# Second attention's preparation in sets on POOL inside the two attentions, and the second batch's query groups in rising order

## The chip, the core and the metric

The kernel is one program on one core of a Trainium2 chip. The metric is the device time of one execution in microseconds. Lower is better. Engines are named as the profile names them: PE (TensorE), PEld (its weight loads), DVE (VectorE), ACT (ScalarE), POOL (GpSimd), SP (SyncE, which here only issues DMAs).

## The reference, cut to what matters

A small vision tower on two images (B = 2) of 64 x 64 pixels with 64 channels. A class token is put ahead, so a batch has N = 4097 tokens of 64 values.

```python
h = tok(x)                                   # convolutions, then the class token
h = h + attn0(layernorm(h))                  # first attention, all keys, one head of 64
h = h + ffn(layernorm(h))                    # has the second attention in it, below
h = h + ssm(layernorm(h))
h = h + moe(layernorm(h))

def ffn(x):                                  # x = layernorm(h)
    g = rmsnorm(x, ln1_w)
    q, k, v = g @ wq.T, g @ wk.T, g @ wv.T   # 4 query heads, 2 key/value heads of 16
    q, k = rope(q), rope(k)
    att = softmax(causal(q @ k.T / 4))
    x = x + (att @ v) @ wo.T
    return x + top2_of_8_experts(rmsnorm(x, ln2_w))
```

## The kernel before

Tokens lie on 128 partitions in NT = 33 tiles of 128 per batch, TT = 66 in all (the last tile of a batch holds one token). Each engine has its own instruction stream and order; semaphores tie them. The stages that matter here follow each other:

**First attention ("A").** The queries of a batch are cut into AG = 9 groups of QG = 456 columns, so there are AGT = 18 groups, index `gi`, the first nine of batch 0. A group has SEG = 8 segments of two score products and their exponentials each. In a segment PE makes scores (L2087), two or three products for the maxima of the next group (L2096, read by DVE L2404), and the value products of the segment before (L2106). Three pairs of PSUM banks go round among scores and maxima, bank 6 collects the values, and bank 7 is taken in turn by the transposes of shifted queries (`shifted`, L2119) and of finished groups (`back`, L2129).

**Preparation of the second attention.** It begins when the last row of the first attention is added (semaphore `a_o`). DVE scales and splits the weights, normalises all tokens twice (layernorm, then rmsnorm: `layer_norm`, `square_sums`), and splits each value into three bfloat16 parts (`split_x`). PE transposes these strings (L285), multiplies them by the split weights (`project`, L389), ACT copies both. Then DVE rotates q and k (rope, L808 to L813) and splits them into strings of six parts (L821 to L830), PE turns them head by head (`heads`, L595), ACT copies them into QB and KB (L715).

**Second attention ("B"), `b_pe`, `b_act`, `b_dve`, `b_pool`.** Again 18 groups of 456 query columns, but causal: group g needs only its first KTG[g] key tiles, 4 for g = 0 up to 33 for g = 8. One (group, key tile) is a step; there are 330. A step is 4 score products on PE (L623, one per head), 4 exponentials on ACT (L732), 4 value products (L654, two steps later), and, on steps at the diagonal, a mask on POOL (L774). Row maxima of the coming groups are found ahead: a unit of maxima is two products of PE (L635, with a mask L639 on the diagonal) into one of two pairs of banks, and one reduction of DVE (L840). There are 612 units. `plan_b` hands them to the steps: for each step it takes the steepest demand of any group still to come, rounded up, and `quota` holds the result. When a group's maxima are complete, `prep` splits them, turns them (L663), and SP sends them by DMA as three more rows of the queries. `back` returns a finished group (L672). `prep` and `back` take a place in the same two-slot round as the maxima:

```python
def slot(n):
    if n >= 2:
        pe.wait_ge(*slot_free[n - 2])
    return slot_bank(n)
```

The order of the groups is `order`: batch 0 rising, batch 1 falling, so that the second batch begins with 33 steps a group and ends with 4. POOL does in A nothing, and in B two fills and the 82 masks.

After B come the experts ("f"), the state space stage and the last experts; no line of theirs changes except that `OF` is now the same memory as a buffer of B.

Of the kernel before, what the change touches and what calls it, by code (L numbers as in the profile page):

```python
# [7 lines left out]
F32 = mybir.dt.float32  # L8
# [34 lines left out]
def tower(nc, I, out):  # L43
# [10 lines left out]
    with ctx:  # L54
# [26 lines left out]
        epsc = sb("epsc", [P, 2])  # L81

        xstr = A0[:, :].rearrange("p (t n) -> p t n", n=256)
        W = A1[:, :].rearrange("p (w n) -> p w n", w=2)
# [82 lines left out]
        KT = A1[:, 0:2 * B * 17 * P].bitcast(F32).rearrange("p (b r n) -> p b r n", b=B, n=P)  # L167
        XH = A1[:, 2 * B * 17 * P:].bitcast(F16).rearrange("p (b n) -> p b n", b=B)
# [17 lines left out]
        ol = a_place([P, 4, D])  # L186
        OT = sb("OT", [P, GW])
        a_m = sem("a_projection_matrix")
# [87 lines left out]
        def transposes(pe, c, ready, done, freed, strings=None):  # L276

            pe.wait_ge(ready, c + 1)
            pe.wait_ge(c_id, 1)
            with pe.Fori(*CHUNKS[c]) as i:  # L280
                for h in range(2):
                    pe.wait_ge(freed, i * 2 + h + 1)
                    for w in range(2):
                        for u in range(TPG):
                            ins = nc.tensor.transpose(bank16(6 + h)[:, (w * TPG + u) * P:(w * TPG + u + 1) * P],  # L285
                                                      (xstr if strings is None else strings)[:, bass.ds((i * 2 + h) * TPG + u, 1),
                                                                                             w * P:(w + 1) * P],
                                                      ident16[:, :])
                    ins.then_inc(done, 1)

        def stack_copies(act, c, done, freed, dst):

            if c == 0:
                act.sem_inc(freed, 2)
            with act.Fori(*CHUNKS[c]) as i:
                for h in range(2):
                    act.wait_ge(done, i * 2 + h + 1)
                    nc.scalar.copy(dst[:, :, bass.ds((i * 2 + h) * GW, GW)],
                                   bank16(6 + h)[:, 0:2 * GW].rearrange("p (w n) -> p w n", w=2)).then_inc(freed, 1)

# [8 lines left out]
        NORM_A, NORM_B, NORM_B2, NORM_F, NORM_S, NORM_G = range(6)  # L309
# [34 lines left out]
        def split_x(dve, count, src, res, ready, strings=None, first=None):  # L344

            ch = lambda ins: link(dve, ln_ch, count, ins)
            for c, (lo, hi) in enumerate(CHUNKS):
                tl = slice(2 * TPG * lo, 2 * TPG * hi)
                if first is not None:
                    first(ch, tl)  # L350
                s = (xstr if strings is None else strings).rearrange("p t (a n) -> p t a n", n=D)[:, tl, :, :]
                x, r = src[:, tl, :], res[:, tl, :]
                ch(nc.vector.tensor_copy(s[:, :, 0, :], x))
                ch(nc.vector.tensor_copy(s[:, :, 3, :], s[:, :, 0, :]))
                ch(nc.vector.tensor_tensor(r, x, s[:, :, 0, :], ALU.subtract))
                ch(nc.vector.tensor_copy(s[:, :, 1, :], r))
                ch(nc.vector.tensor_tensor(r, r, s[:, :, 1, :], ALU.subtract))
                nc.vector.tensor_copy(s[:, :, 2, :], r).then_inc(ready, 1)
                dve.wait_ge(ready, c + 1)

# [4 lines left out]

        def rms(ch, tl):

            ch(nc.vector.tensor_tensor(Q2[:, tl, :], XN[:, tl, :], b3(stat[:, 3, tl], D), ALU.mult))

        def split_w(dve, s, count, w, st, ready, value):  # L370

            ch = lambda ins: link(dve, s, count, ins)
            ch(nc.vector.tensor_copy(st[:, 0, :], w))
            ch(nc.vector.tensor_copy(st[0:D, 1, :], st[0:D, 0, :]))
            ch(nc.vector.tensor_tensor(w, w, st[:, 0, :], ALU.subtract))
            ch(nc.vector.tensor_copy(st[:, 2, :], w))
            ch(nc.vector.tensor_tensor(w, w, st[:, 2, :], ALU.subtract))
            nc.vector.tensor_copy(st[D:P, 1, :], w[D:P, :]).then_inc(ready, 1)
            dve.wait_ge(ready, value)

        def project(pe, c, stacks, n, done, freed):

            with pe.Fori(*CHUNKS[c]) as i:
                for h in range(2):
                    pe.wait_ge(freed, i * 2 + h + 1)
                    for u in range(TPG):
                        tile = bass.ds((i * 2 + h) * GW + u * P, P)
                        for k, w in enumerate((0, 1, 0)):
                            ins = nc.tensor.matmul(PS[:, 4 + h, u * n:(u + 1) * n], W[:, w, tile], stacks[:, k, :],  # L389
                                                   start=(k == 0), stop=(k == 2))  # L390
                    ins.then_inc(done, 1)
# [2179 lines left out]
```

## Time and profile before

| | us |
|---|---|
| three runs | 2929.13, 2938.12, 2939.49 |
| median | 2938.12 |
| the profiled execution | 2935.39 |
| its span, first to last instruction | 2933.6 |
| outside the span | 1.8 |

| engine | busy in the span |
|---|---|
| PE | 2487.6 us, 85% |
| DVE | 2013.9 us, 69% |
| ACT | 1337.6 us, 46% |
| POOL | 279.1 us, 10% |

Times in the trace are microseconds from the first instruction. The program has stages with different limits, so the shares of the whole span say little about a change in one of them; the windows and the timeline of a stage do. PEclk is the granted clock of TensorE in parts of 2.4 GHz.

### The profile page before, as it was taken

How to read it: one execution, taken by the hardware profiler on the slowest of the kernel's cores; microseconds unless marked ns; L12 is line 12 of the kernel's file. 1: busy time of each engine (PE TensorE's matmuls, PEld its weight loads, DVE VectorE, ACT ScalarE, POOL GpSimd, SP SyncE). 2: the span in 40 equal slices, each digit the busy share in tenths (PEclk: the TensorE clock that was granted, in tenths of full speed). 3: DMA queues.
4: the chain of work that ended last, by engine and by line, in shares of the span. 5: the costliest groups of instructions: out<-in, count | busy, mean ns of one | idle time of the engine just before them, and what ended most of it. 6: DMA issues, size and time to landing. Idle time of an engine off the chain costs nothing.

```text
span 2933.6 us, 36846 instructions
## 1 busy us (share of the span) xinstructions
PE 2487.6 (85%) x13558; PEld 947.8 (32%) x13561; DVE 2013.9 (69%) x2884; ACT 1337.6 (46%) x2458; POOL 279.1 (10%) x308
## 2 busy tenths in 40 slices
PE   4359999999993658889999999998699985659999
PEld 1033333333332442223332333336233322243333
DVE  7495556655537768888888886553687878764555
ACT  3144443444443443456666667884333332133333
POOL 5600000000000100000000000004600002400000
PEclk8679999999995557999999999996899995669999
DMA  1200000000000000000000000000000000000000
GB/s 41 58 1 0 1 1 1 1 1 1 1 1 6 0 1 1 1 1 1 1 1 1 1 1 2 1 2 26 1 1 1 1 11 15 1 1 6 8 8 10
DMA packets 21714, 15.84 MB, mean 5 GB/s; under 512 B 19092, under 2 KB 20140, under 8 KB 21292
## 3 DMA queue, kind: packets, MB, share of 16 engines
q1 hardware_dynamic: 21548, 13.61, 1.6%
q8 instruction: 106, 1.74, 0.2%
q14 instruction: 60, 0.49, 0.1%
HBM read 9.21 MB, written 4.19 MB: 5 GB/s over the span
## 4 chain that ended last, share of the span: by engine, by line
PE 66%; DVE 21%; ACT 4%; issue 4%; POOL 3%; SPq 1%; DMA 1%; DVEq 0%; POOLq 0%; ACTq 0%; PEldq 0%
PE PS L654 8%; PE PS L623 8%; PE PS L2106 7%; PE PS L2087 7%; PE PS L635 7%; PE PS L1890 5%; DVE b_chunk_maxima L840 5%; PE PS L1157 5%; PE PS L1901 4%; DVE A L2404 3%; PE PS L2096 3%; PE PS L1181 3%; POOL A L2289 3%; PE PS L924 1%; DVE A L1321 1%
## 5 line engine op out<-in xcount | busy, mean ns | idle before, releaser
L840 DVE TENSOR_REDUCE b_chunk_maxima<-PS 128x2 f32<-128x1024 f32 (+3 forms) x612 | 668.8, 1133 | 186.3 <-PE PS L635 136.7
L732 ACT ACTIVATE A<-PS 128x456 f32<-128x456 f32 (+11 forms) x1320 | 579.8, 520 | 291.4 <-PE PS L623 290.2
L2404 DVE TENSOR_REDUCE A<-PS 128x1 f32<-128x1024 f32 x264 | 309.4, 1219 | 242.1 <-PE PS L2096 241.5
L2247 ACT ACTIVATE A<-PS 128x912 f32<-128x912 f32 x288 | 252.8, 928 | 334.7 <-PE PS L2087 334.7
L635 PE MATMUL PS<-A 96*128 96x512 bf16 (+3 forms) x1224 | 361.9, 375 | 28.9 <-DVE b_chunk_maxima L840 25.8
L623 PE MATMUL PS<-A 99*128 99x456 bf16 (+11 forms) x1320 | 353.2, 344 | 11.0 <-ACT A L732 5.1
L654 PE MATMUL PS<-A 128*17 128x456 f32 (+11 forms) x2640 | 297.7, 522 | 0.0
L2087 PE MATMUL PS<-A 64*128 64x456 f32 x1152 | 261.9, 573 | 0.6 <-ACT A L2253 0.5
L2106 PE MATMUL PS<-A,XN 128*64 128x456 f32 x1152 | 251.9, 559 | 0.0
L623 PEld LDWEIGHTS PS<-A 99*128 99x128 bf16 x1320 | 102.2, 97 | 355.1 <-ACT A L732 261.6
L1252 ACT ACTIVATE A<-PS 128x512 f32<-128x512 f32 (+1 forms) x187 | 109.3, 584 | 189.0 <-PE PS L1159 187.7
L1157 PE MATMUL PS<-A 64*128 64x512 f32 (+1 forms) x374 | 187.5, 610 | 8.2 <-DVE A L1321 7.3
L1836 DVE TENSOR_SCALAR A<-PS,A 128x512 f32<-128x512 f32 (+1 forms) x136 | 99.8, 734 | 133.1 <-PE PS L1890 133.0
L1159 PE MATMUL PS<-A 64*128 64x512 f32 (+1 forms) x374 | 187.5, 610 | 0.0
L1321 DVE TENSOR_TENSOR A<-PS,A 128x512 f32<-128x512 f32 (+1 forms) x187 | 125.3, 670 | 64.5 <-ACT A L1252 64.4
L1861 ACT ACTIVATE A<-PS,A 128x512 f32<-128x512 f32 (+1 forms) x136 | 91.7, 674 | 168.4 <-PE PS L1890 168.1
L1890 PE MATMUL PS<-A 64*128 64x512 f32 (+2 forms) x816 | 161.7, 529 | 0.9 <-ACT A L1064 0.9
L635 PEld LDWEIGHTS PS<-A 96*128 96x128 bf16 x1224 | 115.5, 100 | 145.2 <-DVE b_chunk_maxima L840 69.5
L2096 PE MATMUL PS<-A 128*128 128x512 f16 x528 | 143.7, 391 | 21.9 <-DVE A L2404 16.9
L2087 PEld LDWEIGHTS PS<-A 64*128 64x128 f32 x1152 | 98.9, 187 | 160.0 <-issue 103.6
L774 POOL TENSOR_SCALAR_AFFINE_SELECT A<-A 128x512 f32<-128x512 f32 (+11 forms) x82 | 44.4, 541 | 967.9 <-ACT A L732 967.9
L1327 DVE TENSOR_TENSOR A<-PS,A 128x512 f32<-128x512 f32 (+1 forms) x187 | 126.4, 676 | 8.6 <-DVE A L1321 2.6
(347 smaller groups left out, 2777.9 us busy)
## 6 DMA issues: line engine op xcount, KB each, us to landing
tokens_scratch<-A SPq DMA_DIRECT2D x1, 2048.0 KB, 6.3
H<-tokens_scratch SPq DMA_DIRECT2D x2, 992.0 KB
out_h<-H SPq DMA_DIRECT2D x15, 128.0 KB
A<-in_xpad SPq DMA_DIRECT2D x1, 1584.0 KB, 8.0
A<-in_g_w SPq DMA_DIRECT2D x2, 512.0 KB, 4.1
A<-in_f_w SPq DMA_DIRECT2D x1, 704.0 KB, 4.2
A<-in_f_sel SPq DMA_DIRECT2D x1, 704.0 KB, 6.2
A<-A SPq DMA_DIRECT2D x40, 3.0 KB
```

Of the source, the lines that this page charges most:

```text
L623: nc.tensor.matmul(PS[:, c % 3, lo:QG], KB[0:KR + 3, h // 2, b * NP + j * P:b * NP + (j + 1) * P], QB[b][0:KR + 3, h, g * QG + lo:(g + 1) ...
L635: ins = nc.tensor.matmul(PS[:, k + y, 0:w], QB[b][0:KR, h, t * P:(t + 1) * P], KB[0:KR, kv, b * NP + c * 512:b * NP + c * 512 + w], start= ...
L654: ins = nc.tensor.matmul(PS[32 * h:32 * h + HD + 1, 7, lo:QG], VB[:, b * NT + j, h // 2, :], PB[:, i % 4, h, lo:QG], start=(j == 0), stop= ...
L732: nc.scalar.activation(PB[:, i % 4, h, lo:QG], PS[:, c % 3, lo:QG], ACT.Exp).then_inc(b_ex, 1)
L840: nc.vector.tensor_reduce(MXB[:, t - query_tiles(n)[0], 2 * kv:2 * kv + 2, c], PS[:, k:k + 2, 0:w], AX.X, ALU.max).then_inc(b_s1f, 1)
L1157: nc.tensor.matmul(PS[:, n % 2, 0:w], f.w13[0:D, k * P:(k + 1) * P], XT[0:D, tok], start=True, stop=True)
L1890: ins = nc.tensor.matmul(PS[:, n % 3 * 2 + y, 0:w], wt[hs, p, :], x[hs, tok], start=st, stop=not st)
L2087: ins = nc.tensor.matmul(PS[:, 2 * s_ + h, 0:QG], KT[hs, b, k % KP, :], QT[hs, g * QG:(g + 1) * QG], start=True, stop=True)
L2096: ins = nc.tensor.matmul(PS[:, 2 * s_ + h, :], QPM[:, (b * NT + t) * P:(b * NT + t + 1) * P], XH[:, b, c * 1024 + h * 512:c * 1024 + (h + ...
L2106: ins = nc.tensor.matmul(PS[h * D:(h + 1) * D, 6, 0:QG], XN[:, b * NT + 2 * (k % KP) + h, :], PT[:, k % 4, h, :], start=(k % KP == 0), sto ...
L2247: nc.scalar.activation(PT[:, k % 4, :, :], PS[:, 2 * s_:2 * s_ + 2, 0:QG], ACT.Exp).then_inc(a_ex, 1)
L2404: nc.vector.tensor_reduce(MXA[:, b * NT + t, c:c + 1], PS[:, 2 * s_:2 * s_ + 2, :], AX.XY, ALU.max).then_inc(a_s1f, 1)
```

## The change

The preparation no longer stands between the attentions. It is cut into 18 sets of four tiles (nine per batch; the ninth has one tile). A set goes through: POOL scales the rows (`set_piece`, piece 0), PE turns them ("columns"), ACT copies, PE multiplies them in float32 by the unsplit weights ("rows"), ACT copies, POOL rotates and splits in nine more pieces, PE turns the strings by head ("strings", three parts or two), ACT copies. The sets 0 to 7 run inside A during the groups of batch 1, with bank 7 for all; the strings of set 7 and the sets 8 to 17 run inside the steps of B and take places in its two-slot round. Layernorm and rmsnorm become one normalisation per batch (`norm_...`), spread over DVE, POOL and ACT: for batch 0 in group 9 and 10 of A, for batch 1 in the steps 2 to 13 of B. `order` is rising for both batches. Buffers move so that each batch has its own, and SP loads the weights when the first batch of A is done. In A every user of bank 7 now waits for the one before it.

```diff
-        order = [(0, g) for g in range(AG)] + [(1, g) for g in reversed(range(AG))]
+        order = [(b, g) for b in range(B) for g in range(AG)]
+        SETS = -(-NT // 4)
+        IN_A = 7
+        LAST_PIECE = 9
+        def set_parts(s_):
+            return 3 if s_ < IN_A else 2
+        def a_item(gi, s_):
+            k = gi - AG - 1
+            if k < 0 or k > SETS - 2:
+                return None
+            if s_ in (2, 3):
+                return ("columns", "rows")[s_ - 2], k, 0
+            if s_ in (0, 5, 6) and k:
+                return "strings", k - 1, (0, 5, 6).index(s_)
+        def plan_items():
+            b_items.setdefault(0, []).append(("strings", SETS - 2, 0))
+            b_items.setdefault(1, []).append(("strings", SETS - 2, 1))
+            for s_ in range(SETS - 1, B * SETS):
+                at = 0 if s_ < SETS else 14 + 11 * (s_ - SETS)
+                b_pieces.setdefault(at, []).append((s_, 0))
+                for k in range(1, LAST_PIECE + 1):
+                    b_pieces.setdefault(at + 3 + k, []).append((s_, k))
+                for d_, item in ((1, ("columns", s_, 0)), (3, ("rows", s_, 0)), (13, ("strings", s_, 0)), (14, ("strings", s_, 1))):
+                    b_items.setdefault(at + d_, []).append(item)
+            for at, what in ((2, "sums"), (3, "centre0"), (4, "centre1"), (5, "centre2"), (7, "squares"), (9, "square sums"),
+                             (11, "deviations"), (13, "scales")):
+                b_norm[at] = what
...
         def b_pe(pe):
-            pe.wait_ge(a_o, AGT + B)
-            prepare_pe(pe, b_str, b_t, b_st, (b_w, 1), wqkv, P, b_q, b_qe)
...
+            pe.wait_ge(a_ex, AGT * KP)
+            pe.wait_ge(a_s1f, len(slot_m))
+            pe.wait_ge(a_ot, AGT)
...
+                for what, s_, part in b_items.get(i, []):
+                    bank = slot(item_slot[what, s_, part])
+                    if what == "columns":
+                        set_columns(pe, s_, bank)
+                    elif what == "rows":
+                        set_rows(pe, s_, bank)
+                    else:
+                        set_heads(pe, s_, part, bank)
                 if i >= 2:
                     values(i - 2)
...
+        def set_columns(pe, s_, bank):
+            n = len(set_tiles(s_)[1])
+            pe.wait_ge(b_str, s_ + 1)
+            for r in range(-(-n // 2)):
+                ins = nc.tensor.transpose(PS[:, bank, r * P:(r + 1) * P], X2b[:, 2 * r:2 * r + 2, :].rearrange("p t n -> p (t n)"),
+                                          ident[:, :])
+        def set_rows(pe, s_, bank):
+            pe.wait_ge(b_st, s_ + 1)
+            for u in range(n):
+                ins = nc.tensor.matmul(PS[:, bank, u * P:(u + 1) * P], XTb[:, u // 2, :], wqkv[:, u % 2, :], start=True, stop=True)
+        def set_heads(pe, s_, part, bank):
+            pe.wait_ge(b_hs, s_ + 1)
+            if set_parts(s_) == 3:
+                lots_ = [(part, y) for y in range(2)]
+            else:
+                lots_ = [(c, y) for c in range(2) for y in range(2)] if part == 0 else [(2, y) for y in range(2)]
+            for i, (c, y) in enumerate(lots_):
+                for u in range(n):
...
+        def set_piece(pool, s_, k):
+            if k == 0:
+                tt(X2b[:, 0:n, :], XN[:, tl, :], b3(stat[:, 0, tl], D), ALU.mult).then_inc(b_str, 1)
+                ch(tt(XN[:, tl, :], XN[:, tl, :], b3(stat[:, 3, tl], D), ALU.mult))
+            elif k == 1:
+                pool.wait_ge(b_qe, s_ + 1)
+                ch(nc.gpsimd.tensor_copy(VB[b][:, tb, :, 0:HD], qkv[:, 0:n, 96:P].rearrange("p t (h n) -> p t h n", h=NKV)))
+                ch(tt(r0, hi, si, ALU.mult))
...
+            elif k == 4:
+                ch(tt(hi, hi, r1, ALU.add))
+                ch(spread(q, NH, 0, 6, 2, Q))
+            elif k == 5:
+                ch(tt(Qh, Qh, part_of(q, NH, 0), ALU.subtract))
+                ch(spread(q, NH, 1, 5, 2, Q))
...
         def b_pool(pool):
-            pool.wait_ge(b_qe, GT + 2)
...
             for i, (n, j) in enumerate(steps):
                 if masked(i):
...
+                for s_, k in b_pieces.get(i, []):
+                    set_piece(pool, s_, k)
+                if b_norm.get(i, "").startswith("centre"):
+                    norm_centre(pool, 1, int(b_norm[i][-1]))
```

## Rows read from the trace of the kernel before

**Rows 1.** The page: busy time, and the granted clock in 40 slices of 73 us.
```profile
PE 2487.6 (85%) x13558; PEld 947.8 (32%) x13561; DVE 2013.9 (69%) x2884; ACT 1337.6 (46%) x2458; POOL 279.1 (10%) x308
...
PEclk8679999999995557999999999996899995669999
```

**Rows 2.** Windows: stretch, length, busy time of each engine, PEclk, DMA share, GB/s.
```profile
550.00:875.00 325.00, 317.62 (x1476) 111.25 (x1472) 176.49 (x260) 139.60 (x189) 0.00 (x0) 1.00 0.00 1
882.00:1084.00 202.00, 105.90 (x726) 84.27 (x726) 151.85 (x243) 90.89 (x121) 14.38 (x2) 0.54 0.01 3
1084.00:1209.00 125.00, 98.54 (x532) 34.19 (x533) 98.08 (x124) 41.85 (x100) 7.27 (x13) 0.77 0.00 1
1614.00:2000.00 386.00, 374.22 (x2585) 122.50 (x2586) 253.04 (x294) 293.82 (x682) 22.15 (x41) 1.00 0.01 1
```

**Rows 3.** Timeline, end of A: start, us, engine, line, operation, tiles [idle before].
```profile
881.79 0.21 DVE L2441 SCALAR_TENSOR_TENSOR H<-A,H 1x64 f32<-1x64 f32 x1
...
886.52 0.23 DVE L782 CAST A<-A 128x128 bf16<-128x128 f32 x1 [4.52 <-DMA A<-in_neg]
...
888.99 0.95 DVE L338 TENSOR_REDUCE stat<-H 128x12 f32<-128x768 f32 x1
```

**Rows 4.** Groups of instructions between 882 and 1084: busy, mean ns, idle before.
```profile
L595 PE MATMUL PS<-ident,A 128*96 128x128 bf16 x396 | 63.8, 333 | 47.0 <-DVE A L821 41.1 <-issue 2.7 <-ACT A L715 2.0
...
L821 DVE CAST A<-A 128x576 bf16<-128x576 f32 (+3 forms) x48 | 25.4, 530 | 1.7
```

**Rows 5.** Timeline, start of B.
```profile
1085.02 0.78 DVE L840 TENSOR_REDUCE b_chunk_maxima<-PS 128x2 f32<-128x256 f32 x2
...
1099.89 0.94 PE L623 MATMUL PS<-A 99*128 99x456 bf16 x2 [4.60 <-DMA A<-A]
```

**Rows 6.** Windows of the score products L623 alone (four are one step).
```profile
1209.00:1267.00 58.00, 15.14 (x60) 4.43 (x58) 0.97 0.00 1
1540.00:1600.00 60.00, 25.19 (x92) 6.89 (x90) 1.00 0.00 1
1795.00:1830.00 35.00, 17.57 (x64) 4.77 (x62) 1.00 0.00 1
```

**Rows 7.** The exponentials L732: duration min/median/max in ns.
```profile
L732 ACT ACTIVATE A<-PS x1320: 172/550/692, 1100.5 to 1999.2; 128x456 f32<-128x456 f32 x154, 128x328 f32<-128x328 f32 x2, 128x72 f32<-128x72 f32 x2, 128x400 f32<-128x400 f32 x2
```

**Rows 8.** Timeline of a step of B with a `prep` in it.
```profile
1495.42 0.56 PE L623 MATMUL PS<-A 99*128 99x456 bf16 x2
...
1497.96 0.33 PE L663 MATMUL PS<-ident,A 128*12 128x128 bf16 x3 [0.73 <-DVE b_chunk_maxima L840]
...
1499.05 0.56 PE L623 MATMUL PS<-A 99*128 99x456 bf16 x2
```

**Rows 9.** Timeline of a segment of A with two float32 transposes in it.
```profile
550.37 1.80 PE L2087 MATMUL PS<-A 64*128 64x456 f32 x8
...
552.10 0.44 PE L2119 MATMUL PS<-ident,A 128*128 128x128 f32 x2
...
552.47 1.75 PE L2106 MATMUL PS<-A,XN 128*64 128x456 f32 x8
```

**Rows 10.** Timeline at 188 us: bfloat16 transposes at full clock.
```profile
188.60 0.61 PE L2057 MATMUL PS<-ident,A 128*128 128x128 bf16 x8 [0.31 <-ACT A L2226]
```

**Rows 11.** Groups of POOL's instructions by form.
```profile
L1609 POOL TENSOR_TENSOR A<-A 128x384 f32<-128x384 f32 x22 | 21.9, 994 | 0.0
...
L1728 POOL CAST A<-A 128x1024 bf16<-128x1024 f32 x1 | 2.0, 2002 | 294.1 <-DMA A<-in_g_mask 294.1
...
L1108 POOL CAST A<-A 128x1408 bf16<-128x1408 f32 x1 | 1.4, 1356 | 3.4 <-DMA A<-in_f_sel 3.4
```

**Rows 12.** Timeline of POOL: small chained instructions.
```profile
2015.56 0.19 POOL L1442 TENSOR_TENSOR A<-A,table_product 128x1 f32<-128x1 f32 x1
2015.83 0.19 POOL L1443 TENSOR_TENSOR table_product<-A 128x1 f32<-128x1 f32 x1
2016.10 2.27 POOL L1444 TENSOR_TENSOR A<-A 128x1 f32<-128x1 f32 x1
```

**Rows 13.** Timeline of ACT: a change of function table.
```profile
900.96 1.28 ACT L331 ACT_TABLE_LOAD   x1
```

More of the change, by code:

```diff
@@ L274, in tower @@
         NCH = len(CHUNKS)
[L276 to L299, printed above, removed]
         def link(e, s, count, ins):
@@ new lines, in tower, with plan_bank7, take @@
+        plan_items()
+        bank7_free, bank7_at = [], {}
+        def plan_bank7():
+            def take(user, sem_, count):
+                bank7_at[user] = len(bank7_free)
+                bank7_free.append((sem_, count))
+            for half in range(2):
+                take(("shifted", 0, half), a_qt, half + 1)
+            for gi in range(AGT):
+                for s_ in range(SEG):
+                    if s_ == 1 and gi:
+                        take(("back", gi - 1, 0), a_fr, gi + (gi - 1) // AG)
+                    if s_ == 2 and gi == AG:
+                        take(("back last", 0, 0), a_fr, AG + 1)
+                    item = a_item(gi, s_)
+                    if item is not None:
+                        what, k, part = item
+                        if what == "strings":
+                            take(item, b_hk, 3 * k + part + 1)
+                        else:
+                            take(item, b_st if what == "columns" else b_qe, k + 1)
+                    if gi + 1 < AGT and s_ in (4, 7):
+                        take(("shifted", gi + 1, s_ // 7), a_qt, 2 * gi + 3 + s_ // 7)
+            take(("back", AGT - 1, 0), a_fr, AGT + 1)
+            take(("back last", 1, 0), a_fr, AGT + B)
@@ L2160, in _ @@
                         back_last(0)
+                    item = a_item(gi, s_)
+                    if item is not None:
+                        what, k, part = item
+                        bank7(*item)
+                        if what == "columns":
+                            set_columns(pe, k, 7)
+                        elif what == "rows":
+                            set_rows(pe, k, 7)
+                        else:
+                            set_heads(pe, k, part, 7)
                     if gi + 1 < AGT and s_ in (4, 7):
@@ L2267, in _ @@
                         exps(gi * KP + 2 * s_ + k)
+                    item = a_item(gi, s_)
+                    if item is not None:
+                        what, k, part = item
+                        if what == "columns":
+                            set_columns_kept(act, k, 7)
+                        elif what == "rows":
+                            set_rows_kept(act, k, 7)
+                        else:
+                            set_heads_kept(act, k, part, 7)
                     if s_ == 0 and gi:
```

495 lines of the change are left out of this document (276 added, 219 removed).

## The prediction, made before the changed kernel ran

> **What bounds the kernel now.** I read the page first, for busy time and granted clock [rows 1]: PE is the busiest engine, but its clock is granted at half, 1.2 GHz, in slices 12 to 14, about 880 to 1100 us. The windows show why [rows 2]: from 882 to 1084 PE is busy for 106 of 202 us where it is busy for 318 of 325 in the group before, POOL for 14, and DVE for 152. That is the preparation of the second attention. The groups of this window are DVE's casts and copies and the head transposes waiting for them [rows 4]. Its ends are exact in the timeline: A's last row is added at 881.79 + 0.21 = 882.0, and B's first maximum is reduced at 1085.0 [rows 3, 5].
>
> Behind it B has three regimes. Counting the score products, four to a step [rows 6]: with three units of maxima a step takes 58/15 = 3.87 us, with two 60/23 = 2.61, with one 35/16 = 2.19. The first is DVE's pace (98 of the first 125 us busy [rows 2]), the second PE's, the third ACT's, 4 x 0.55 = 2.20 [rows 7]. A itself is PE's: 98% busy from 550 to 875 [rows 2]. So work that is moved off the gap and onto PE in A or in a two-unit step costs its full length, and work on POOL costs nothing as long as it is in time, since POOL does nothing in A and 22 of 386 us in B's second half [rows 2].
>
> **The gap goes.** PE's wait on `a_o` and DVE's on it leave; sets 0 to 6 are in place when A ends, and the maxima of the first group need set 0 alone. DVE still ends A at 882.0, clears its maxima and can reduce at 882.3: 1085.0 - 882.3 = -202.7 us. What is late next is DVE in the first steps of B, as before.
>
> **PE's part of a set.** "Columns" are two float32 transposes; in A two such put the next product 0.37 us later [rows 9]: 0.4. "Rows" are four float32 products of 128 columns on all 128 rows. L2087 makes 4 x 456 columns in 1.73 us, two half-height products side by side [rows 9]; a full-height one has no partner, so 2 x 1.73/1824 = 1.9 ns a column, and 512 columns make 0.95. "Strings" are 24 bfloat16 transposes; eight take 0.61 us with about 0.22 of that the last one's tail, so (0.61 - 0.22)/7 = 0.056 each [rows 10]: 1.35. A set is 2.7 us of PE, as against 24 transposes at half clock and three bfloat16 products a tile before.
>
> **In A:** eight times columns and rows, 10.8, and the strings of seven sets, 9.4: 20. The copies on ACT (four a set, some 4 us) lie beside 140 us busy in 325 [rows 2]; bank 7's users are a segment apart, 3.4 us or more, so I cost their new chain at nothing; were that cover gone it would be a copy's 1 us for each of 38 users. The normalisation of batch 0: six reductions of 704 values on DVE by L338's 768 in 0.95 us [rows 3], three squares, and two changes of table at 1.28 [rows 13]: ACT stands for about 3 us twice, PE has one segment of slack, I take 3 (0 to 6). A: **+23** (19 to 30).
>
> **In B** an item takes a place in the two-slot round. A `prep` in a two-unit step shows the price [rows 8]: PE stood 0.73 us for DVE's reading of the slot, and the step took 1499.05 - 1495.42 = 3.63 instead of 2.64. I take 0.7 for each item beside its own work: columns 1.1, rows 1.65, strings 0.9 + 0.7 and 0.45 + 0.7, in all 5.5. The first strings make two copies of 1024 on ACT, some 2 us in one lump, between the exponentials of two steps; PE can be three score products ahead, I add 0.6: **6.1 a set**. Seven full sets (10 to 16) fall in two-unit steps: 43; the one-tile set 17 with the strings of its own: 3. Twelve items (the strings of 7, set 8, set 9, half of 10) fall in the DVE-bound first 29 steps. There PE has room, but while an item holds a slot DVE finds no unit ready ahead: one unit of PE's work, 1024 columns at 0.44 ns or, at half clock, 0.88, I take 0.8: 10. The normalisation of batch 1 in the steps 2 to 13 is six reductions on the bound engine: 5. B: **+61**. Bounds: without the 0.7 and the lump 24, with twice the stand 90.
>
> **POOL.** Twenty instructions a set, the products and sums on 2432 values a partition, the copies as many. A small one is issued every 0.27 us, of which 0.19 runs [rows 12]; a product of 384 takes 0.99, so (0.99 - 0.19)/384 = 2.1 ns a value; a cast 0.96 ns a value in one row and 1.95 in the other [rows 11]. 20 x 0.27 + 2432 x 2.1 + 2432 x (0.96 to 1.95) = 5.4 + 5.1 + (2.3 to 4.7) = 13 to 15, and now and then one takes 2 us longer [rows 12]: say 16. Piece 0 (1.6) can be done early, the other nine have, in A, from the copy of the rows (segment 3, about 18 us into a group of 325/9 = 36 [rows 2]) to segment 0 of the next: 21 us; in B nine steps, 24. It fits, with 5 us to spare. None of these rows has inner runs of 8 or 16 values or a copy spread over strides as here; that is the largest unknown, with no gain below and the slower rival above. Queued behind POOL's pieces in B are its masks: the values wait for them two steps later, 5 us, against a piece of 2 us at most; nothing.
>
> The Trainium skill, "GPSIMD Engine Reference", Engine selection, says elementwise work belongs on VectorE, GpSimd being about two times slower with two inputs. DVE's reduction of 768 values in 0.95 us is 1.2 ns a value [rows 3] against POOL's 2.1, so the trace agrees, and the move is right only because POOL is idle; by the page alone the time would not change, unless POOL is twice as slow again as my sum.
>
> **The order.** By the planner's rule, 44 steps had three units, 181 two, 94 one and 10 none (step 0 has 16 in both); rising, 28, 240, 24 and 37. At 3.87, 2.61, 2.19, and 2.2 for none (ACT) [rows 6, 7]: -16 x 3.87 + 59 x 2.61 - 70 x 2.19 + 27 x 2.2 = -61.9 + 154.0 - 153.3 + 59.4 = -1.8. The diagonal steps, short for ACT, fall now more often in PE-bound ones, where they save less: +2 to +4. Together **0** (-2 to +5). It makes the other thing possible: batch 1's maxima are first wanted at about step 124, its last set is in place at 116.
>
> **Clock.** B began at half clock and got the full one at about 1130. It now comes right behind A at full clock, but those steps wait for DVE: **-2** (0 to -6). The DMA of the rows now waits for the one before; groups are at least four steps apart, 9 us: nothing. The last group's end and the experts stay as they are.
>
> **Sum,** against the profiled execution's 2935.4: 2935.4 - 202.7 + 23 + 61 + 0 - 2 = 2814.7, say **2815**. That execution lies 2.7 below the median of the three runs, within their 10 us.
>
> **Rivals.**
> 1. *Items are cheap in B*: their stands hide in DVE's or ACT's time. For it: ACT and DVE have slack in two-unit steps. Against: the 0.73 of the `prep`. Time 2935.4 - 202.7 + 20 + 24 - 2 = 2775.
> 2. *POOL is a little late*: 26 us a set. PE stands (26 - 21) x 7 in A and (26 - 24) x 8 in B: +51, 2866.
> 3. *The clock falls* in the 33 last steps of B, without maxima, where PE works some 1.7 of 2.2 us (2.61 less two units, 4 x 512 columns at the 0.44 ns of [rows 10]). A step would take 3.4: +40, 2855. Against it: full clock throughout B's second half, with one unit or none [rows 2].
> 4. *The other side*: POOL is the bound. The short runs and spread copies cost 34 us a set. PE stands (34 - 21) x 7 + (34 - 24) x 8 = 171: 2986. It decides from the point where the stands eat the 121 us won, at about 31 us a set, twice my sum.
> 5. *The gap doesn't go*: B's first maxima wait for sets not done. The sets of A are ordered ahead of `a_o` on POOL, so this is case 2 or 4 again or a few us.
>
> **How the numbers follow.** The forecast (2795 to 2840) 0.62; rival 1 0.12; rival 2 0.10; rival 3 0.06; rival 4 0.05; within the bound of no change, from between 2 and 4, 0.03; rest 0.02, faster. The range takes the forecast with its bounds, rivals 2 and 3 up to 2860, and half of rival 1: 2780 to 2860. A measurement of this kernel can tell 0.5% from no change, 15 us. Faster 0.92, same 0.03, slower 0.05.
>
> **What would show it.** Right: the first L840 follows the last H row within 1 us; the group of A with a set takes 38.5 us for 36; steps of B with an item take about 1 us more than 2.64, and no PE wait names POOL; POOL's nine pieces take 12 to 16 us in A. Wrong: idle time of PE before strings put down to POOL; a group's PE waits on ACT behind the first strings of over 1 us; half clock in B's last 80 us; steps of the first third at over 3.9 us.

## The result, and the profile after

| | before | after |
|---|---|---|
| runs, us | 2929.13 to 2939.49 (4) | 2825.25, 2829.56, 2830.52, 2836.55 |
| median | 2938.43 | 2830.04 |
| profiled execution | 2935.39 | 2829.56 |
| its span | 2933.6 | 2827.8 |

The ratio is 0.9639 (95%: 0.9612 to 0.9667), so the change takes 3.6% off. The forecast of 2815 is 14.6 us below the profiled execution and 15.0 below the median; the time lies in the range of 2780 to 2860.

The page of after answers to [rows 1]: PE lost 38 us of busy time, DVE 137, ACT 18, and POOL gained 193.

```profile
PE 2450.0 (87%) x13397; PEld 910.7 (32%) x13397; DVE 1877.4 (66%) x2660; ACT 1319.3 (47%) x2440; POOL 471.8 (17%) x687
...
PEclk7669999999998689999999999995999986679999
```

The long valley of the clock in slices 12 to 14 [rows 1] is gone. A shorter dent is left in the slices 12 to 14 of after, about 850 to 1060 us (slices counted from 0, as there). That is where B now begins.

Windows of after, with the columns of [rows 2]: groups 9 to 17 of A, the first 15 us of B, its steps 0 to 28, the steps 29 to 131, the steps 132 to 164, and batch 1 of B.

```profile
556.00:894.00 338.00, 330.04 (x1688) 130.62 (x1686) 188.92 (x268) 169.43 (x228) 99.85 (x172) 1.00 0.01 2
...
904.00:919.00 15.00, 6.32 (x29) 3.12 (x30) 7.71 (x16) 0.57 (x1) 8.10 (x3) 0.50 0.00 1
919.00:1077.00 158.00, 127.84 (x689) 46.35 (x689) 117.08 (x142) 66.50 (x146) 28.87 (x61) 0.79 0.00 1
1077.00:1392.00 315.00, 289.96 (x1999) 103.18 (x1992) 235.25 (x242) 212.68 (x461) 89.39 (x181) 0.99 0.00 1
1392.00:1487.00 95.00, 87.55 (x594) 29.71 (x593) 75.47 (x97) 62.23 (x139) 2.58 (x5) 0.98 0.01 1
1487.00:1893.00 406.00, 386.41 (x2555) 117.93 (x2554) 271.39 (x288) 292.67 (x674) 21.83 (x40) 0.99 0.00 1
```

A is still PE's, 98% busy, and POOL now works beside it for 100 of 338 us. The window of 202 us at half clock [rows 2] has become nothing: the timeline of after has the last row of A and the first maximum of B half a microsecond apart, as against [rows 3, 5].

```profile
903.50 0.21 DVE L2604 SCALAR_TENSOR_TENSOR H<-A,H 1x64 f32<-1x64 f32 x1
...
904.06 0.76 DVE L972 TENSOR_REDUCE b_chunk_maxima<-PS 128x2 f32<-128x256 f32 x2
```

What grew is seen in one step of B with items in it. The step with the second strings of one set and the rows of the next runs from 1142.96 to 1148.70, 5.74 us where a plain two-unit step takes 2.64. Timeline of PE in after (L780 scores, L611 strings, L595 rows):

```profile
1142.96 0.56 PE L780 MATMUL PS<-A 99*128 99x456 bf16 x2
...
1145.27 0.65 PE L611 MATMUL PS<-ident,A 128*96 128x128 bf16 x8
...
1146.71 1.16 PE L595 MATMUL PS<-A,OF 128*128 128x128 f32 x8 [0.80 <-DVE b_chunk_maxima L972]
...
1148.70 0.56 PE L780 MATMUL PS<-A 99*128 99x456 bf16 x2
```

The brackets are the same kind of stand as that of the `prep` in [rows 8]: the item has its slot only when DVE has read the unit of maxima that was there. The waits of after, from 555 to 1893 us, say it for all items (engine, tile and line that waited, releaser: us, times, longest; L793 are the products of the maxima, L972 is DVE's reduction of them):

```profile
PEld PS L793 <- DVE b_chunk_maxima L972: 53.7, 87, 4.5
...
PEld PS L611 <- DVE b_chunk_maxima L972: 15.6, 18, 1.1
...
PEld PS L584 <- DVE b_chunk_maxima L972: 8.1, 9, 1.0
PEld PS L595 <- DVE b_chunk_maxima L972: 8.0, 10, 1.0
...
PE PS L793 <- ACT A L642: 3.2, 5, 1.1
```

Items (strings L611, columns L584, rows L595) wait for DVE's reading of slots. The last row is PE waiting for ACT's copies of the strings (L642). No row of PE's names POOL.

Where the 105.8 us of the span come from, measured in the two traces from score product to score product (in A from exponential to exponential), with the kernel of the first experiment between them to part the order from the rest:

| part | forecast | measured |
|---|---|---|
| from A's last exponential to B's first scores | -202.7 | 227.5 to 24.9: -202.6 |
| A, groups 9 to 17 | +23 | 317.2 to 337.5: +20.3 |
| B, steps 0 to 28 | +13 | 134.9 to 158.5: +23.6 |
| B, items in the steps 29 to 131 | +46 | 270.6 to 314.4: +43.8 |
| the order of the groups | 0 | +9.0 |
| batch 1 of B beside that; start; tail | 0 | -1.0; +1.3; -0.2 |

### The profile page after: what moved, and what is told of

Its sections match the earlier page's. It is cut to its first block, busy times and chain, and to the rows that moved or that the text cites. A ratio compares the mean times of both kernels' runs of the same rounds, so it can differ in the third digit from the quotient of the medians.

```text
span 2827.8 us, 35773 instructions
## 1 busy us (share of the span) xinstructions
PE 2450.0 (87%) x13397; PEld 910.7 (32%) x13397; DVE 1877.4 (66%) x2660; ACT 1319.3 (47%) x2440; POOL 471.8 (17%) x687
## 4 chain that ended last, share of the span: by engine, by line
PE 68%; DVE 19%; ACT 4%; issue 3%; POOL 3%; SPq 1%; DMA 1%; DVEq 0%; POOLq 0%; ACTq 0%; PEldq 0%
PE PS L815 9%; PE PS L780 8%; PE PS L2245 7%; PE PS L2226 7%; PE PS L793 7%; DVE b_chunk_maxima L972 6%; PE PS L2029 5%; PE PS L1296 5%; PE PS L2040 4%; DVE A L2567 3%; PE PS L2235 3%; PE PS L1320 3%; POOL A L2451 3%; PE PS L1063 1%; ACT A L886 1%
## 5 line engine op out<-in xcount | busy, mean ns | idle before, releaser
L972 DVE TENSOR_REDUCE b_chunk_maxima<-PS 128x2 f32<-128x1024 f32 (+3 forms) x612 | 667.5, 1133 | 199.8 <-PE PS L793 160.2
L886 ACT ACTIVATE A<-PS 128x456 f32<-128x456 f32 (+12 forms) x1320 | 578.5, 518 | 273.6 <-PE PS L780 272.1
L793 PE MATMUL PS<-A 96*128 96x512 bf16 (+3 forms) x1224 | 367.1, 379 | 27.5 <-DVE b_chunk_maxima L972 22.3
L780 PE MATMUL PS<-A 99*128 99x456 bf16 (+12 forms) x1320 | 355.1, 347 | 20.8 <-ACT A L886 15.6
L815 PE MATMUL PS<-A 128*17 128x456 f32 (+12 forms) x2640 | 300.1, 526 | 0.0
L780 PEld LDWEIGHTS PS<-A 99*128 99x128 bf16 x1320 | 102.2, 98 | 375.7 <-ACT A L886 270.0
L2235 PE MATMUL PS<-A 128*128 128x512 f16 x528 | 142.7, 388 | 23.1 <-DVE A L2567 16.8
L793 PEld LDWEIGHTS PS<-A 96*128 96x128 bf16 x1224 | 117.2, 101 | 134.8 <-DVE b_chunk_maxima L972 53.7
L956 POOL TENSOR_SCALAR_AFFINE_SELECT A<-A 128x512 f32<-128x512 f32 (+15 forms) x82 | 44.6, 544 | 670.5 <-ACT A L886 670.2
```

Of the source, the lines that this page charges most:

```text
L780: nc.tensor.matmul(PS[:, c % 3, lo:QG], KB[b][0:KR + 3, h // 2, j * P:(j + 1) * P], QB[b][h // 2][0:KR + 3, h % 2, g * QG + lo:(g + 1) * Q ...
L793: ins = nc.tensor.matmul(PS[:, k + y, 0:w], QB[b][kv][0:KR, y, t * P:(t + 1) * P], KB[b][0:KR, kv, c * 512:c * 512 + w], start=True, stop= ...
L815: ins = nc.tensor.matmul(PS[32 * h:32 * h + HD + 1, 7, lo:QG], VB[b][:, j, h // 2, :], PB[:, i % 4, h, lo:QG], start=(j == 0), stop=True, ...
L886: nc.scalar.activation(PB[:, i % 4, h, lo:QG], PS[:, c % 3, lo:QG], ACT.Exp).then_inc(b_ex, 1)
L972: nc.vector.tensor_reduce(MXB[:, t - query_tiles(n)[0], 2 * kv:2 * kv + 2, c], PS[:, k:k + 2, 0:w], AX.X, ALU.max).then_inc(b_s1f, 1)
L2235: ins = nc.tensor.matmul(PS[:, 2 * s_ + h, :], QPM[:, (b * NT + t) * P:(b * NT + t + 1) * P], XH[b][:, c * 1024 + h * 512:c * 1024 + (h + ...
```

## The experiments

Each median stands beside runs of the kernel before on the same chip, whose medians were 2936.8 for the experiments 1 to 4, 2936.9 for 5 to 8, and 2936.0 for 9 and 10. The median of after, 2830.04, stands beside a before of 2938.4, so a difference of 1 to 3 us against it shows nothing. Edits are made to the kernel after, except the first. "Steps 0 to 28" and the like are measured in the trace as in the table above.

**1. The order alone**, on the kernel before (query tiles and finished tiles follow the new order, and the DMA of a group's rows waits for the one before).

```diff
-        order = [(0, g) for g in range(AG)] + [(1, g) for g in reversed(range(AG))]
+        order = [(0, g) for g in range(AG)] + [(1, g) for g in range(AG)]
```

> The kernel before with the order of the groups made rising for both batches, and the row DMAs of a group made to wait for those of the group before, as in the change; nothing else. Theory, from the changed kernel's trace: the order costs about 10 us. The prep of the small groups of batch 1 move from one-unit steps, where ACT is the bound and a prep costs 0.2 us, into two-unit steps of batch 0, where it costs 1 us or more, and group (1, 8) with its 33 steps runs at ACT's 2.2 us. Then the run takes 2935 + 10 = 2945 (2940 to 2952), with groups (0, 3) and (0, 4) some 20 us shorter, group (0, 8) 7 us longer and batch 1 some 22 us longer. Rival, the forecast: the order costs nothing, 2935 (2933 to 2940), and the 10 us came from the sets.

Measured: 2941.54 (11 runs, 2940.62 to 2949.4), ratio 1.0023 (1.0014 to 1.0032). The profiled execution took 2945.79. Its parts against before are 0 in the steps 0 to 28, 292.0 to 270.6 in 29 to 131 (no step there has three units of maxima any more, 16 had), 86.7 to 94.3 in 132 to 164, and 385.9 to 408.7 in batch 1 (104 of its steps have two units, 61 had): +9.0 in all. By the medians it is some 5, by the ratio 7, by the profiles 9. The order is not free, and my 0 falls. The theory of this run holds in the total; how far its reason, the moved preps, carries it comes out of the table.

Sorting the steps from 29 on by units, by whether they touch the diagonal, and by whether a `prep` or `back` stands in them parts the 9.0. Mean us of one, with the count:

| kind | before | rising |
|---|---|---|
| three units, plain, full / diagonal | 3.74 (10) / 3.49 (5) | none |
| two, plain, full | 2.60 to 2.63 (138) | 2.59 to 2.66 (163) |
| two, plain, diagonal | 2.27 to 2.42 (31) | 2.38 to 2.45 (53) |
| one, plain, full / diagonal | 2.17 (63) / 1.83 (22) | 2.22 (22) / 2.20 (1) |
| none, plain, full / diagonal | none / 1.74 (7) | 2.19 (27) / 1.82 (7) |
| `prep` in a one-unit step, full | 2.40 (3), with a `back` too 3.79 (1) | none |
| `prep` in a two-unit step, full, steps 132 to 164 | none | 4.48 (3) |
| `prep` in a two-unit step, full, elsewhere | 4.26 (5) | 3.65 (5) |

If every `prep` and `back` step cost what a plain one of its kind costs, before would be 26 to 27 us shorter from step 29 on and this kernel 30. So 3 to 4 of the 9.0 are theirs and 5 to 6 the plain steps'. The steps 132 to 164 are dear mostly by their preps and backs: 5.7 of their 7.6. The timeline of PE shows the first, at step 132:

```profile
1507.52 0.60 PE L630 MATMUL PS<-A 96*128 96x512 bf16 x2
1510.37 0.33 PE L658 MATMUL PS<-ident,A 128*12 128x128 bf16 x3 [2.24 <-DVE b_chunk_maxima L835]
```

This `prep` belongs to batch 1's first group and follows that group's last unit of maxima at once, so PE stands 2.24 us until DVE has read and split them.

**2. The items of a step behind its values** (`b_pe`): the values of two steps before don't stand in the queue behind an item that waits for its slot.

```diff
+                if i >= 2:
+                    values(i - 2)
                 for what, s_, part in b_items.get(i, []):
...
-                if i >= 2:
-                    values(i - 2)
```

> The changed kernel with PE's columns, rows and strings in B issued after the value products of the step instead of before them. Theory: an item's cost beyond its own work, about 0.7 us, is PE standing until DVE has read the slot; 0.9 us of value products first lets DVE finish, so the 36 items lose up to 0.7 each: 2830 - 20 = 2810 (2803 to 2818), and a step of two units with a columns item takes 3.0 instead of 3.57. Rival: the cost is ACT's copies or the banks' round itself, and the stand only moves to the next unit: 2830 (2826 to 2834).

Measured: 2811.29 (2807.97 to 2814.37), 0.9574 (0.9558 to 0.959), 19 us below after by the medians. The steps 29 to 131 fell from 314.4 to 305.4, the steps 0 to 28 from 158.5 to 145.0, so more than half of the gain lies in the first 29 steps, where the half clock fell too, from 65.7 to 41.6 us. A step with columns fell from 3.57 to 2.91, one with first strings from 4.23 to 3.72; the step with strings and rows stayed at 5.74. The timelines of PE show step 48, which has columns (L584), first after, then this kernel:

```profile
1137.47 0.44 PE L584 MATMUL PS<-ident,OF 128*128 128x128 f32 x2 [0.50 <-DVE b_chunk_maxima L972]
1137.84 0.96 PE L815 MATMUL PS<-A 128*17 128x456 f32 x8
1138.73 0.56 PE L780 MATMUL PS<-A 99*128 99x456 bf16 x2
```

```profile
1119.05 0.56 PE L780 MATMUL PS<-A 99*128 99x456 bf16 x2
...
1121.69 0.44 PE L584 MATMUL PS<-ident,OF 128*128 128x128 f32 x2
...
1121.96 0.55 PE L780 MATMUL PS<-A 99*128 99x456 bf16 x2
```

The bracket is gone and the next scores follow at once. So 0.5 to 0.7 us of an item's price was the stand and not its work: the prediction's 0.7 is shown, as an upper value, for items that are alone in their step.

**3. Prep, back and items behind the values.** The same move for the other two users of the round.

```diff
+                if i >= 2:
+                    values(i - 2)
                 for m in prep_at.get(i, []):
                     prep(m)
...
-                if i >= 2:
-                    values(i - 2)
```

> As the run before it, with prep and back too after the value products. Theory of the stand: 17 more preps and 17 backs lose up to 0.7 each, a further 10 to 15 us: 2798 (2790 to 2808). Rival: a prep or a back that comes later delays the next group's rows or the release of the output bank, and nothing is gained beyond the run before, or it is lost again: the same as that run or 5 us above.

Measured: 2797.68 (2790.14 to 2806.9), 0.9519 (0.9502 to 0.9537), another 14 below. Its profiled execution is the slowest of its four (2806.9), and in that one the steps 132 to 164, which have preps and backs and no items, took 91.9 for 94.3 in after and 95.9 in experiment 2. Their three full `prep` steps took 3.87 in the mean for 4.48 in after, and the `back` step 41 took 3.12 for 3.80, so the stand was theirs too. The rest of the gain doesn't show in that trace, so where it lies is known only in part.

**4. Sets 9 to 17 and the second normalisation 30 steps later.** This takes them out of the steps 0 to 28, where DVE sets the pace.

```diff
-                at = 0 if s_ < SETS else 14 + 11 * (s_ - SETS)
+                at = 0 if s_ < SETS else 44 + 11 * (s_ - SETS)
...
-                b_norm[at] = what
+                b_norm[at + 30] = what
```

> The changed kernel with batch 1's normalisation and its sets 9 to 17 all 30 steps later, so that they lie in steps of two units. Theory: in the first 29 steps DVE is the bound, and the normalisation's six reductions (5 us) and the items of sets 9 and 10 (some 5 of them at 1.5 us) cost there more than in two-unit steps, where DVE has slack and an item costs 0.9 to 1.6: the first 29 steps become 12 us shorter, the later ones 7 us longer, 2830 - 5 = 2825 (2819 to 2830). Rival: the first steps are long because TensorE's clock is granted at half there, and they stay as long; then 2830 to 2837.

Measured: 2823.95 (2821.58 to 2830.08), 0.9624 (0.9607 to 0.9642). The total is as expected, the parts are not: steps 0 to 28 are 20.6 shorter (137.9), the later ones 7.6 (29 to 131) and 6.9 (132 to 164) longer. Nearly all of the +23.6 of the first 29 steps is thus tied to what stood in them, only 3.0 being left with set 8 and the strings of set 7, and two thirds of it comes back elsewhere.

**5. The second normalisation left out.** Batch 1's sums, squares and scales in the steps 2 to 13 are not computed, so batch 1 enters the second attention without its normalisation.

```diff
-                if b_norm.get(i) == "sums":
-                    norm_sums(dve, 1)
-                elif b_norm.get(i) == "square sums":
-                    norm_square_sums(dve, 1)
...
```

> The changed kernel without the normalisation of batch 1 in the steps 2 to 13 of B (six reductions and two reciprocals on DVE, three squares, two square roots and two changes of table on ACT, the centring on POOL): batch 1 goes on with rows that aren't normalised. Theory: DVE is the bound in these steps, so its six reductions of 0.82 us come back whole, and step 10, 6.8 us instead of 3.4 before, loses the 3 us in which three of them stand in one row; the steps 0 to 28 become 7 us shorter (5 to 9): 2823. Rival: they were long because of the items and the half clock, and the steps become at most 2 us shorter: 2828.

Measured: 2823.79 (2819.42 to 2828.21), 0.9612 (0.9585 to 0.9639). The steps 0 to 28 took 151.5 for 158.5; step 10 alone, 3.39 for 6.77. After's timeline shows what stood there (DVE's sums of squares, and ACT's two changes of table, 1.28 each as in [rows 13]):

```profile
984.92 2.46 DVE L737 TENSOR_REDUCE stat<-A 128x11 f32<-128x704 f32 x3
...
988.57 1.03 PE L793 MATMUL PS<-A 96*128 96x512 bf16 x2 [2.78 <-DVE b_chunk_maxima L972]
...
992.44 1.28 ACT L744 ACT_TABLE_LOAD   x1
...
994.29 1.28 ACT L886 ACT_TABLE_LOAD   x1
```

Three reductions in one step hold DVE for 2.46 us and PE stands for 2.78. The first three reductions, in step 2, had no such price: the steps 2 to 4 take 15.4 us with them and 15.8 without.

**6. POOL made slower by one product of 512 values ahead of each of a set's nine later pieces.**

```diff
         def set_piece(pool, s_, k):
...
+            if k:
+                for _ in range(1):
+                    ch(tt(ballast[:, :], ballast[:, :], ballast[:, :], ALU.mult))
...
```

> The changed kernel with one more POOL product of 512 values a partition ahead of each of a set's nine later pieces (chained, about 1.35 us each): the nine pieces take 10.5 + 12 = 22.7 us instead of 10.5. Theory (POOL is free while a set fits its window): the window in A is 21 us or a little more, so A stands for 0 to 2 us in each of seven sets, and B 0 to 1: 2830 + 8 = 2838 (2830 to 2848). Rival: POOL's work weighs on DVE through a shared way to memory, or its masks come late, and each microsecond of it costs: 17 sets of 12 us is 200 us more of POOL, and even a tenth of it would be 20 us: 2850.

Measured: 2845.84 (2843.32 to 2852.36), 0.9694 (0.9667 to 0.9721), 16 above after. The nine pieces take 19.7 us. A is unchanged (337.7): there POOL has the room that I gave it. In B the steps 29 to 131 grew by 20.6, to 335.0, and no string waits for POOL: piece 0 of the next set is queued behind the late pieces of this one, and the columns wait for it. The waits of this kernel now have a row of PE's that names POOL (L585 are the columns):

```profile
PE PS L585 <- POOL OF L682: 9.6, 4, 2.6
```

The steps 37, 48, 59 and 81, which have columns, are 8.2 us longer than in after, and the `prep` steps 47 and 66 another 3.3. The other 9 of the 20.6 lie in small amounts, and their cause stays open.

**7. The same with two products**, about 18 us more a set than in after.

> As the run before it, with two such products ahead of each piece: the nine pieces take 35 us. The forecast's rival of a late POOL, set on purpose: PE stands (35 - 21) x 7 = 98 us in A and (35 - 24) x 8 = 88 us in B: 2830 + 186 = 3016 (2960 to 3030), slower than the kernel before; the stands are at the strings. Rival: sets run into each other less than that, since a set's pieces can start before the strings of the one before are turned, and POOL catches up in the free part of a group: less than 100 us in all, 2900.

Measured: 2952.44 (2950.3 to 2960.08), 1.0063 (1.0036 to 1.0091): slower than before. The expected 3016 (2960 to 3030) is missed. The nine pieces take some 28.7 us and not 35, the products having cost 1.04 to 1.08 each and not 1.35. A's groups go from 36.5 to 40.4 us up to 46 to 51 (337.5 to 409.8 in all), and its waits of PE between 600 and 960 show why:

```profile
PE PS L612 <- POOL A L672: 55.3, 7, 9.1
```

Strings (L612) wait seven times, up to 9.1 us. B's steps 29 to 131 take 365.5, and PE's stands for POOL are there at the columns again (32.2 us between 555 and 1500). That is the prediction's fourth rival, made on purpose. Its mechanism is right for A. Its prices are too low: for 28.7 us a set it gives (28.7 - 21) x 7 + (28.7 - 24) x 8 = 92 us over after, and 122 were measured. Between the experiments 6 (19.7 us, +16) and 7 (28.7 us, +122) a straight line, an estimate, meets the time of before at some 27 us a set, not at 31. At 10.5 the kernel is far from it either way.

**8. Experiments 3 and 4 together, with 12 steps a set instead of 11**, so that no step holds strings and rows both. The first strings then share a step with the next set's columns.

```diff
-                at = 0 if s_ < SETS else 14 + 11 * (s_ - SETS)
+                at = 0 if s_ < SETS else 44 + 12 * (s_ - SETS)
...
```

> The changed kernel with three edits: prep, back and the items after the value products; batch 1's normalisation and sets 30 steps later; and the sets 12 steps apart instead of 11, so that the second strings of a set and the rows of the next one no longer fall in one step (that step took 5.74 us of 2.64, 3.10 for two items, with the items late as well). Theory: 2830 - 32 (all late) - 6 (30 steps later) - 5 (the pair parted, 0.7 in each of seven sets) = 2787 (2780 to 2794). Rival: the late items and the shift save the same time in the first 29 steps, since both give TensorE's clock back there, and the two don't add: 2798.

Measured: 2801.98 (2800.21 to 2805.24), 0.9538 (0.9513 to 0.9563). My 2787 is missed by 15 and the rival, that the gains don't add, is 4 off. It is no faster than experiment 3 alone, though the steps 0 to 28 are down to 133.3; the steps 29 to 131 are at 312.7 against 304.9 there.

**9. The same with 11 steps.** The difference to 8 is the spacing, to 3 the shift.

> The run before (all late, 30 steps later) with sets 11 steps apart as in the change. In that run, at 12 apart, the first strings fell in the step of the next set's columns (3.79 us), the second strings in the next (4.78) and the rows in a third (4.33): 5.0 us above 2.64 each, against 4.9 in the late run at 11 apart, where columns took 3.33, first strings 3.72 and the pair 5.74. Theory: the two ways to lay the items cost the same, and the run is at 2800 (2795 to 2806), the first 29 steps at 134 us and the next 103 at 310 to 313. Rival: the pair in one step was the dear part even with late items; then this run is 5 us above the one before, 2807.

Measured: 2802.36 (2797.49 to 2803.2), 0.9541 (0.9526 to 0.9556). Spacing does nothing (2801.98 and 2802.36); the pair in one step is no dearer than two steps with one each. The shift, once the values go first, brings nothing either: its parts against experiment 3 are -10.8, +2.9, +7.9 and -4.5.

**10. As 9, with every set's strings in three parts**, so that ACT has no two copies in a row.

```diff
         def set_parts(s_):
-            return 3 if s_ < IN_A else 2
+            return 3
...
```

> As the run beside it, but with the strings of every set in three parts, as in A, one step each (13, 14 and 15 steps after the set's start): 8 transposes and one copy a part, instead of 16 transposes and two copies and then 8 and one. Theory: two copies in one lump on ACT, 2 us, are what the first strings cost beyond PE's work (1.08 of 1.59 is left with late items); split, each part costs 0.5 to 0.7, so a set's strings cost 1.8 instead of 1.1 + 1.0, and nothing is won: 2800 (2796 to 2806). Rival: the lump delays the exponentials and through them more than its own step, and a third part without it saves 0.5 to 1 us a set: 2793.

Measured: 2796.94 (2794.16 to 2797.38), 0.9525 (0.9511 to 0.9539), 5 below experiment 9. Step by step, the first strings fall from 3.71 to 3.27 and the step of second strings and rows from 5.74 to 4.83, while the new third part takes 3.40 where a plain step takes 2.64: some 0.6 us less a set, so the added item costs less than the lump of two copies that it takes apart. The steps 29 to 131 as a whole are not shorter in the two traces (309.9 and 307.8), so where the 5 us lie is not shown. This and experiment 3 are the fastest kernels here, 1.2% and 1.1% below the changed one; their runs overlap.

## Why the prediction was right, and where its steps failed

**The bound and the gap** are right. The first L972 follows the last row of H by 0.35 us (within 1 us was said), and -202.6 stands for -202.7.

**A** is right in kind and a little oversized: 20.3 for 23. Groups with a set go from 38.0 to 40.4 and from 33.9 to 36.5, so a set costs about 2.5 for the 2.7 of the three terms, and the mean of the two kinds is 38.5 for 36.0, as was said. The new chain of bank 7's users cost nothing that the trace shows, as forecast.

**Items in two-unit steps** are right: 43.8 for 46. By the commonest step of each kind, a set's columns cost 0.93 (1.1 forecast), its first strings 1.59 (2.2, the lump in it), its second strings and the next set's rows, which share one step, 3.10 (2.8): 5.62 a set for 6.1. Experiment 2 shows that the stand is real and can be avoided for items alone in a step; where two share one, moving them left 5.74 as it was. That the second then waits for the slot of a unit that DVE still reads is argued from the bracket at L595. Rival 1, the cheap items, is out. One of the signs against the forecast came, at its very edge: PE waits for ACT behind strings five times, 1.1 us at most (the row L793 <- L642), and experiment 10, which takes the two copies apart, is 5 us faster than 9.

**Items and normalisation in the steps 0 to 28** failed in size: 23.6 for 13, and this is the larger part of the miss. Two terms fell. One is the clock, -2: B begins at half clock, not at full. PE has made the first units of B's maxima at 900 and stands until DVE reads one, 4.32 us (timeline of PE in after), and the clock is granted at 0.50 from 902.7 on, all of the window from 904 to 919, in which PE works 6.3 of 15 us:

```profile
900.01 0.22 PE L797 MATMUL PS<-A,ident 128*128 128x128 bf16 x1
904.54 0.40 PE L793 MATMUL PS<-A 96*128 96x256 bf16 x1 [4.32 <-DVE b_chunk_maxima L972]
```

In the steps 0 to 28 it had half clock for 65.7 us of 158.5, as against 45.1 of 134.9 before. Windows of these steps in the experiments 3, 4, 5 and 6, in that order:

```profile
919.00:1063.50 144.50, 117.43 (x689) 43.85 (x690) 117.01 (x142) 65.54 (x145) 28.77 (x61) 0.85 0.00 1
```

```profile
918.00:1056.00 138.00, 110.95 (x646) 39.62 (x647) 110.76 (x134) 56.79 (x132) 12.46 (x33) 0.86 0.00 1
```

```profile
919.00:1070.00 151.00, 121.42 (x689) 44.47 (x689) 111.59 (x134) 61.44 (x139) 23.95 (x55) 0.84 0.00 1
```

```profile
919.00:1072.50 153.50, 120.81 (x690) 44.31 (x691) 116.79 (x142) 66.61 (x146) 48.64 (x81) 0.84 0.00 1
```

Experiment 6 has the same work on PE, DVE and ACT in these steps as after (DVE 116.8 and 117.1 us) and more on POOL, and yet takes 153.2 instead of 158.5, at a mean clock of 0.84 instead of 0.79: 17.2 us less at half clock, 5.3 less time, about 0.31 us for each. By that ratio, an estimate, the 20.6 us more at half clock in after than in before are 6 of the 23.6, where -2 was forecast.

The other term is the 0.8 an item. Step 28 has two items, the second strings of set 9 and the rows of set 10, and had the full clock throughout in both kernels: it took 3.74 in before, 3.75 in experiment 4, where these items are gone, and 6.55 in after. That is 2.8 us for two items, 1.6 forecast. The normalisation came out near its 5: the steps 10 to 12, where PE has no item, are 5.5 us longer than in before, with 10.3 of their 14.5 us at half clock. Without the normalisation the stretch was 7.0 shorter, but also 16.1 us less of it at half clock, 5 by the same ratio. No kernel here sets the clock by itself, and it is different from run to run, so the exact split among clock, normalisation and items stays open. That the stalls of DVE's steps and the clock feed each other is argued from these rows, not shown.

"Steps of the first third at over 3.9 us" was named as a sign against the forecast. As it was put it could not tell: before has 16 such steps among its first 110 already, after has 38. What counts is the growth: step 10 went from 3.39 to 6.77, step 12 from 3.22 to 4.55, step 17 from 5.62 to 9.06.

**The order** failed: 0 (-2 to +5) forecast, +9.0 in the profile of experiment 1, 5 by its medians. The counts of units were right; the prices were not. The 3.87 us of a three-unit step came from a stretch with preps and backs in it, and the sixteen that go cost 3.74 or 3.49 without them, so they save some 3 us less. The diagonal steps, forecast at +2 to +4, go from 1.83 with one unit to 2.43 with two, 0.60 each where a full step loses 0.42: 22 x 0.18 = 4, the upper end of what was forecast. And preps and backs were not counted, +3 to 4: a `prep` costs 2.40 - 2.17 = 0.2 in a full one-unit step, 1.9 in the two-unit steps 132 to 164 and 1.0 in the other two-unit steps of the rising order (3.65 - 2.6). I had priced the items of the new sets by their regime and not the steps that were there already.

**POOL** was oversized: 10.5 us for the nine pieces, 12 to 16 forecast, and below its lower end. The timeline of POOL in after, pieces of the second set:

```profile
652.69 0.29 POOL L683 COPY A<-A 128x128 f32<-128x128 f32 x1 [27.20 <-ACT A L629]
653.06 0.59 POOL L684 TENSOR_TENSOR OT<-A 128x192 f32<-128x192 f32 x1
...
657.06 0.82 POOL L671 CAST A<-A 128x768 bf16<-128x768 f32 x1
657.97 0.67 POOL L697 TENSOR_TENSOR A<-A 128x256 f32<-128x256 f32 x1
...
662.90 0.29 POOL L671 CAST A<-A 128x128 bf16<-128x128 f32 x1
```

Short inner runs and copies spread over strides, the largest unknown, cost no more than the long ones of [rows 11]: 768 values are cast in 0.82 us, 1.1 ns each, and 256 are subtracted in 0.67, which is 0.19 + 256 x 1.9 ns. The products came out near their price. The term that was too large is the copies: less 0.19 each, the eight casts and copies of the nine pieces take 0.8 ns a value, where the sum had 0.96 to 1.95 and a microsecond or two on top for rare long instructions. The error had no price: in A even 19.7 us a set cost nothing (experiment 6). In B that much did cost, and experiment 7 shows the end of the room in A. The Trainium skill, "GPSIMD Engine Reference", Engine selection, has GpSimd about two times slower than VectorE with two inputs and about at line rate with one. The trace agrees in kind: 1.9 ns a value for two inputs is some 1.5 times the 1.2 ns of DVE's reduction [rows 3], and a cast of 768 takes 1.1.

**The clock in the last 33 steps** (rival 3) stayed full: 0.99 from 1487 to 1893, and the last group took 69.4 us from its first step to its 33rd, 2.17 a step, where rival 3 had 3.4. Rivals 2 and 5 did not occur.

In sum, the terms were off by 0.1 (gap), -2.7 (A), +10.6 (first steps), -2.2 (items), +9.0 (order) and +0.1 (start, tail, rest of batch 1), which is the 14.9 by which the span missed the forecast's 2812.9. The total is nearer than its two worst terms together, since A and the later items came out below their forecast.

## What to carry to other kernels

Work moved off a serial gap onto the binding engine costs its busy time at the least: here 2.5 us a set where the engine runs undisturbed, and 5.6 where each piece must win a place in a round that another engine frees. Put such a piece behind everything in the queue that doesn't need it: letting the ready products go first gave 1.1%, while other places and parts of the items gave 0.2% at most. When an order of work is changed, price the fixed small steps (preps, returns) by the regime in which each now falls, and not the bulk alone.

## What the runs showed of the hardware

- PE's clock fell during a stand of 4.32 us between the end of A and the first scores of B: the trace of after grants the full clock from 230 to 902.7 us and 0.50 from 902.7 to 940.3. PE was busy for 6.5 of the 18.9 us from 900 to 918.9, and for 18.6 of the next 21.4. The clock then changed between its two levels in pieces until 1066.6.
- The same program gets a different clock from one execution to the next, and the time goes roughly with it: the four runs of after are 2825.25, 2829.56, 2830.52 and 2836.55 at mean clocks of 0.919, 0.916, 0.918 and 0.912; those of experiment 3 lie 16.8 us apart, 2790.14 at 0.927 and 2806.9 at 0.918. Which of the two leads isn't shown. A difference of 5 us between two single traces of such a kernel can't be put down to an edit by the total alone.
- Small or strided instructions, chained on POOL, cost about what long rows do: less 0.19 us each, 192 values in short runs (0.59 us) take 2.1 ns a value, the rows of 384 of [rows 11] 2.1 too, and products of 512 in one row (1.04 to 1.08) 1.7.
